# K of the first unit and V of the first two units as eight block products, with the block sums of Wk and Wv made later

## The diff under test

The product of K for unit 0 and those of V for units 0 and 1 are made of the raw blocks of x and of the weights, eight products each (`blocks`), without the four sums. The low parts of the raw blocks of Wk and Wv come first; the sums `t1`, `t3`, `t2`, `n4` are made afterwards, in place in the buffers of the raw blocks, those of Wk before K of unit 1, those of Wv in units 1 and 2. Three raw blocks of Wv's second half are loaded again for that. Results leave the banks by one addition (`k_block`, with the bias) or one ScalarE copy (`v_block`). The x tiles of unit 0 come in halves. The work for Wq starts at unit 2, slot 4 instead of unit 1, and that for Wo is put into units 6 and 7; slabs for the absolute sums use a third buffer at first.

```diff
@@ -66,6 +66,7 @@
...
+W_RAW = ("q11", "q12", "q21", "q22")
+W_SLOT = {"q11": 0, "t2": 1, "t3": 2, "q12": 2, "t1": 3, "q21": 4, "n4": 5, "q22": 6}
+W_PROD = ("q11", "t2", "t3", "t1", "q21", "n4", "q22")
+W_HALVES = ([(w, p, n) for w in "kv" for n in W_RAW for p in (0, 1)] +
+            [("k", p, n) for n in ("t2", "t3", "t1", "n4") for p in (0, 1)] +
+            [("v", 0, n) for n in ("t1", "t2", "n4", "t3")] + [("v", 1, n) for n in ("t2", "t3", "t1", "n4")])
+W_SUMS = ([("k", p, n) for n in ("t1", "t3", "t2", "n4") for p in (0, 1)] +
+          [("v", p, n) for p in (0, 1) for n in ("t1", "t3", "t2", "n4")])
...
+BLOCKS = (("11", "q11", 0), ("21", "q11", 1), ("11", "q12", 2), ("21", "q12", 3),
+          ("12", "q21", 0), ("22", "q21", 1), ("12", "q22", 2), ("22", "q22", 3))
...
+WQ_FIRST = 20
...
+    def x_block(w, a):
+        t, c = (xa, xb)[int(a[0]) - 1][w % 2], 4 * (int(a[1]) - 1)
+        lo = xk[:] if a == "21" else xlo[:, {"11": 0, "12": 4, "22": 5}[a], :, :]
+        return cut(t, "p c (t two) -> p c t two")[:, c:c + 4, :, 1], lo
...
@@ -508,24 +597,26 @@
             e.dma_start(out=rb[u % 2][:], in_=x1bd[tb, :, :]).then_inc(d_rb[u % 2], 16)
             e.dma_start(out=ra[u % 2][:], in_=x1bd[ta, :, :]).then_inc(d_ra[u % 2], 16)
 
-        for n in ("q11", "q12", "q22", "q21"):
-            for p in range(2):
-                load_quarter(wkT, p, n, d_wkq[4 * p + ("q11", "q12", "q21", "q22").index(n)])
-            if n == "q11":
-                load_x(0)
+        load_half_x(0, 0)
+        load_first("k", "q11", 0)
+        load_half_x(1, 0)
+        load_first("k", "q11", 1)
+        load_first("k", "q12", 0)
+        load_first("k", "q12", 1)
+        load_half_x(0, 1)
+        load_first("k", "q21", 0)
+        load_half_x(1, 1)
+        load_first("k", "q21", 1)
+        load_first("k", "q22", 0)
+        load_first("k", "q22", 1)
         e.dma_start(out=bk_r[:], in_=bkd[None, :].broadcast_to([128, D])).then_inc(d_bkvq, 16)
+        for n in W_RAW:
+            load_first("v", n, 0)
+            load_first("v", n, 1)
         e.dma_start(out=b1_c[:], in_=b1d[:, :]).then_inc(d_b1o2, 16)
-        for n in ("q11", "q12", "q22", "q21"):
-            load_quarter(wvT, 2, n, d_wvq[("q11", "q12", "q21", "q22").index(n)])
+        e.wait_ge(d_xa[1], 16)
+        e.wait_ge(d_xb[1], 16)
         load_x(1)
-        e.wait_ge(v_wt, n_sum(2, 1))
-        load_quarter(wvT, 3, "q12", d_wvq[1])
-        load_quarter(wvT, 3, "q22", d_wvq[3])
-        e.wait_ge(v_wlo, n_half(2, 0))
-        load_quarter(wvT, 3, "q11", d_wvq[0])
-        e.wait_ge(v_wlo, n_half(2, 4))
-        e.wait_ge(v_wt, n_sum(2, 3))
-        load_quarter(wvT, 3, "q21", d_wvq[2])
         load_gam(0)
         load_gam(1)
...
@@ -546,15 +637,18 @@
                     load_slab("q", q, q % 2, slab_src(q // 2 + NJ * (q % 2)))
                 continue
             for slot in range(8):
-                if slot == 4:
-                    for k in wo_chunks(m)[2:]:
-                        load_slab("wo", k, k % 2, woT[k, :, :])
-                if slot == 6:
-                    if m < 4:
-                        load_slab("wq", m, 0, wqT[m, :, :])
-                        load_slab("wq", m, 1, wqT[m + 4, :, :])
-                    for k in wo_chunks(m + 1)[:2]:
-                        load_slab("wo", k, k % 2, woT[k, :, :])
+                if m == 1 and slot == 7:
+                    e.wait_ge(v_wlo, n_half("v", 0, "t1"))
+                    load_quarter("v", 1, "q12", wagain["q12"], d_wvq[1])
+                    e.wait_ge(v_wlo, n_half("v", 0, "n4"))
+                    load_quarter("v", 1, "q22", wagain["q22"], d_wvq[3])
+                    load_quarter("v", 1, "q21", wagain["q21"], d_wvq[2])
+                if 2 <= m <= 5 and slot == (3 if m == 2 else 2):
+                    load_slab("wq", m - 2, 0, wqT[m - 2, :, :])
+                    load_slab("wq", m - 2, 1, wqT[m + 2, :, :])
+                for k in WO_LOAD.get((m, slot), ()):
+                    load_slab("wo", k, k % 2, woT[k, :, :])
                 for g in gams(m, slot):
...
+        def blocks(w, wt, name, base, counter):
+            for k, (a, n, bank) in enumerate(BLOCKS):
+                hi, lo = x_block(w, a)
+                if w == 0 and k in (0, 1, 4, 5):
+                    e.wait_ge(v_xl, {0: 1, 1: 2, 4: 3, 5: 4}[k])
+                elif k == 1:
+                    e.wait_ge(v_xl, n_xl(2))
+                if w == 1 and k == 0:
+                    e.wait_ge(v_kva, 3)
+                s = W_SLOT[n]
+                for c in range(4):
+                    if c % 2 == 0 and w == 0 and a[0] == "1":
+                        e.wait_ge(v_wlo, n_half(name, c // 2, n))
+                    out = PB[base + bank][:, :]
+                    adds = k >= 4
+                    e.matmul(out, hi[:, c, :], wt[:, s, 0, c, :], start=(k < 4 and c == 0), stop=False,
+                             skip_group_check=adds)
+                    e.matmul(out, hi[:, c, :], wt[:, s, 1, c, :], start=False, stop=False, skip_group_check=adds)
+                    last = e.matmul(out, lo[:, c, :], wt[:, s, 0, c, :], start=False, stop=(c == 3),
+                                    skip_group_check=adds)
+                if k:
+                    last.then_inc(counter, 1)
...
+        blocks(0, wkT_, "k", 0, t_k)
+        blocks(0, wvT_, "v", 4, t_x)
+        for m in range(1, NM):
...
@@ -933,8 +1058,11 @@
                     e.transpose(p7[0:1, 128:256], absps[:, 72:73], ident[:]).then_inc(t_gam, 1)
                 if i == 4 and m == NS:
                     k_sums(0)
-            for i in range(7):
-                v_product(m, i)
+            if m == 1:
+                blocks(1, wvT_, "v", 4, t_x)
+            else:
+                for i in range(7):
+                    v_product(m, i)
         for n in range(NM):
...
+        def v_block(m, k):
+            e.wait_ge(t_x, 7 * m + 4 + k)
             if m:
                 e.wait_ge(t_kv, m)
-            e.activation(vp[1][:].rearrange("p (a b) -> p a b", b=129)[:, 0:4, 0:128], 
-                         p4[:, :].rearrange("p (a b) -> p a b", b=128), AF.Identity).then_inc(s_v11, 1)
+            e.activation(v_heads(1 - k % 2, k // 2), PB[4 + k][:, :].rearrange("p (a b) -> p a b", b=128),
+                         AF.Identity).then_inc(s_v11, 1)
 
...
+        for w in "kv":
+            for n in W_RAW:
+                w_hi(w, 0, n)
+                w_hi(w, 1, n)
         k_exp(0, 0)
         k_exp(0, 1)
+        v_block(0, 0)
+        v_block(0, 1)
+        w_hi("k", 0, "t2")
+        w_hi("k", 1, "t2")
+        v_block(0, 2)
+        w_hi("k", 0, "t3")
+        w_hi("k", 1, "t3")
+        v_block(0, 3)
+        w_hi("k", 0, "t1")
+        w_hi("k", 1, "t1")
+        k_start(1)
         side(0, 7)
-        for m in range(1, NM):
+        w_hi("k", 0, "n4")
+        w_hi("k", 1, "n4")
+        for slot in range(4):
+            side(1, slot)
+        k_exp(1, 0)
+        k_exp(1, 1)
+        for slot in range(4, 7):
+            side(1, slot)
+        w_hi("v", 0, "t1")
+        w_hi("v", 0, "t2")
+        v_block(1, 0)
+        w_hi("v", 0, "n4")
+        w_hi("v", 0, "t3")
+        v_block(1, 1)
+        v_block(1, 2)
+        v_block(1, 3)
+        side(1, 7)
+        for m in range(2, NM):
             side(m, 0)
             k_start(m)
             side(m, 1)
+            if m == 2:
+                w_hi("v", 1, "t2")
+                w_hi("v", 1, "t3")
+                w_hi("v", 1, "t1")
+                w_hi("v", 1, "n4")
             side(m, 2)
             side(m, 3)
             k_exp(m, 0)
...
+        def w_sum(w, p, n):
+            second = w == "v" and p == 1
+            if n == "t1":
+                q12 = wagain["q12"] if second else wbuf[w, p, "q12"]
+                e.wait_ge(v_wlo, n_half(w, p, "q12"))
+                if second:
+                    e.wait_ge(d_wvq[1], 32)
+                e.tensor_tensor(wbuf[w, p, "t1"][:], q12[:], wbuf[w, p, "q11"][:], op=OP.subtract).then_inc(v_wt, 1)
+            elif n == "t3":
+                e.wait_ge(v_wlo, n_half(w, p, "q22"))
+                if second:
+                    e.wait_ge(d_wvq[3], 32)
+                e.wait_ge(v_wt, n_sum(w, p, "t1"))
+                t = wbuf[w, p, "t3"]
+                e.tensor_tensor(t[:], wbuf[w, p, "t2"][:], t[:], op=OP.subtract).then_inc(v_wt, 1)
+            elif n == "t2":
+                e.wait_ge(v_wt, n_sum(w, p, "t3"))
+                t = wbuf[w, p, "t2"]
+                e.tensor_tensor(t[:], t[:], wbuf[w, p, "t1"][:], op=OP.subtract).then_inc(v_wt, 1)
...
-        def w_lo(p, i):
-            n = ("q11", "t2", "q12", "t1", "q21", "t2", "q22")[i]
-            c = 2 * (p % 2)
-            w = (wkT_, wvT_)[p // 2]
-            e.wait_ge(s_wh, n_half(p, i))
-            e.tensor_tensor(w[:, i, 1, c:c + 2, :], wtmp[p][n][:], w[:, i, 0, c:c + 2, :],
+                e.wait_ge(v_wlo, n_half(w, p, "q21"))
+                if second:
```

(349 more changed lines are left out.)

185 lines of the change are left out of this document (80 added, 105 removed).

## What the kernel has to compute

```python
def attn(x, Wq, bq, Wk, bk, Wv, bv, Wo, bo):        # x: 16 x 2048 x 1024, float32
    q, k, v = (heads(x @ W.T + b) for W, b in ((Wq, bq), (Wk, bk), (Wv, bv)))   # 16 heads of 64
    q, k = exp(q - max(q, -1)), exp(k - max(k, -1))
    kv = einsum('bhsd,bhse->bhde', k, v)
    denom = einsum('bhqd,bhd->bhq', q, sum(k, axis=2)) + 1e-06
    y = einsum('bhqd,bhde->bhqe', q, kv) / denom[..., None]
    return y @ Wo.T + bo
def ffn(x, W1, b1, W2, b2):                          # W1: 4096 x 1024
    quantize = lambda W: clip(round(W / (mean(abs(W)) + 1e-5)), -1, 1)
    return relu(x @ quantize(W1).T + b1) @ quantize(W2).T + b2
x = layernorm(x + attn(x, ...))
x = layernorm(x + ffn(x, ...))
```

## The kernel as it stood

| | before |
|---|---|
| measured, median of 3 (lowest to highest) | 3016.87 us (3012.75 to 3268.26) |
| profiled execution, device time | 3012.26 us |
| its span, slowest core (core 2) | 3010.4 us |
| spans of the 8 cores | 2994.9 to 3010.4 us |
| mean granted TensorE clock, core 2 | 0.989 |
| TensorE (PE) busy | 2919.7 us, 97% |
| VectorE (DVE) busy | 2123.3 us, 71% |
| ScalarE (ACT) busy | 897.8 us, 30% |

### Profiler output for the unedited kernel

One profiled execution on the slowest core, in us unless ns is written; L12 is line 12 of the kernel. 1 busy time (PEld: TensorE's weight loads), 2 busy tenths in 40 slices (PEclk: granted clock), 3 DMA queues, 4 the chain that ended last, 5 costly groups with the idle time before them and its releaser, 6 DMA issues.

```text
span 3010.4 us, 48805 instructions; the slowest of 8 cores (2994.9 to 3010.4 us)
## 1 busy us (share of the span) xinstructions
PE 2919.7 (97%) x17460; PEld 1727.9 (57%) x17460; DVE 2123.3 (71%) x2693; ACT 897.8 (30%) x1523; POOL 487.0 (16%) x465
## 2 busy tenths in 40 slices
PE   4999999998999999999999999999999999999998
PEld 1455445554455444455888888888864444444443
DVE  8776688887877777775576666666558767676763
ACT  4344401001343333334444443334311111111112
POOL 0110023331121111112111111111121112121111
PEclk8999999999999999999999999999999999999999
DMA  5666623337133332324644344543543333343331
GB/s 147 204 200 219 222 84 109 102 119 227 57 112 117 108 119 84 101 83 133 215 156 153 120 158 155 162 136 129 200 175 126 126 140 128 124 154 112 140 126 42
DMA packets 174604, 415.80 MB, mean 138 GB/s; under 512 B 12368, under 2 KB 94304, under 8 KB 164384
## 3 DMA queue, kind: packets, MB, share of 16 engines
q1 hardware_dynamic: 135328, 269.27, 27.6%
q0 software_dynamic: 39040, 143.42, 13.5%
HBM read 268.98 MB, written 143.66 MB: 137 GB/s over the span
## 4 chain that ended last, share of the span: by engine, by line
PE 91%; DVE 3%; DMA 3%; issue 2%; ACT 1%; SPq 0%; DVEq 0%; ACTq 0%; POOL 0%; POOLq 0%
PE p L919 13%; PE p L918 13%; PE p L873 13%; PE p L875 13%; PE p L667 9%; PE p L669 9%; PE p L670 9%; PE p L737 2%; PE p L813 2%; PE p L816 2%; PE p L817 2%; PE p L814 2%; PE p L818 2%; PE p L815 2%; DMA xb<-xfm 1%
## 5 line engine op out<-in xcount | busy, mean ns | idle before, releaser
L873 PE MATMUL p<-boph,w1s 128*128 128x256 bf16 x3584 | 786.3, 273 | 6.6 <-DVE bopl L1794 5.1
L875 PE MATMUL p<-bopl,w1s 128*128 128x256 f16 x3584 | 786.3, 273 | 0.0
L873 PEld LDWEIGHTS p<-boph,w1s 128*128 128x128 fp8e4 x3584 | 351.5, 98 | 50.1 <-issue 8.8
L875 PEld LDWEIGHTS p<-bopl,w1s 128*128 128x128 fp8e4 x3584 | 351.5, 98 | 41.4
L919 PE MATMUL p<-w2b,lS 128*128 128x512 fp8e4 x768 | 291.1, 379 | 0.0
L918 PE MATMUL p<-w2b,fS 128*128 128x512 fp8e4 x768 | 291.1, 379 | 0.0
L918 PE MATMUL p<-w2b,fA 128*128 128x512 fp8e4 x512 | 194.0, 379 | 0.0
L919 PE MATMUL p<-w2b,lA 128*128 128x512 fp8e4 x512 | 194.0, 379 | 0.0
L1827 DVE TENSOR_TENSOR lA<-fA 128x2048 f16<-128x2048 f32 x48 | 139.8, 2912 | 61.9 <-DMA fA<-hd 61.8
L1827 DVE TENSOR_TENSOR lS<-fS 128x2048 f16<-128x2048 f32 x64 | 169.3, 2646 | 4.8
L670 PE MATMUL p<-wkT_,xlo 128*128 128x512 bf16 x448 | 172.5, 385 | 0.0
(11 more groups left out here) (310 smaller groups left out, 5861.4 us busy)
## 6 DMA issues: line engine op xcount, KB each, us to landing
hd<-st POOLq DMA_DIRECT2D x128, 512.0 KB, 5.4
fA<-hd SPq DMA_DIRECT2D x64, 1024.0 KB, 6.8
xa<-xfm SPq DMA_DIRECT2D x32, 512.0 KB, 6.0
xb<-xfm SPq DMA_DIRECT2D x32, 512.0 KB, 7.2
gsl<-w1r SPq DMA_DIRECT2D x32, 512.0 KB, 5.2
gsl<-w2r SPq DMA_DIRECT2D x32, 512.0 KB, 5.6
wsl<-w1r SPq DMA_DIRECT2D x32, 512.0 KB, 3.4
xt<-xtm SPq DMA_DIRECT2D x32, 512.0 KB, 3.4
```

What stands on the lines that cost most here:

```text
L873: e.matmul(bank[:, 0:256], w1s[:, j, i, c, :], boph[g % 2][:, i, c, :], start=(not adds and c == 0), stop=False, skip_group_check=adds)
L875: last = e.matmul(bank[:, 0:256], w1s[:, j, i, c, :], bopl[g % 2][:, i, c, :], start=False, stop=(c == 3), skip_group_check=adds)
```

## Expected

TensorE was taken to be starved of operands in the first two units and full behind them. 25 us of idle time plus 8 of clock less 7 for added matmuls gave 26 us off, predicted 2990 us, range 2978 to 3007.

## On the chip

Change in run time: -0.85%.

The kernel after takes 2990.45 us (median of 6 runs; the kernel before, on the same chip, 3015.61 us), 25 us less. The ratio is 0.9915 with a 95% interval of 0.9893 to 0.9936. The profiled execution took 2990.26 us, its slowest core is again core 2, with a span of 2988.6 us. By the two profiled executions the difference is 22 us (3012.26 and 2990.26), and the spans of the 8 cores are 22.5 us shorter on their mean; the rest of the 25 us lies within the scatter of the kernel before (3008 to 3031 us, and one run of 3268).

What follows compares the result with a forecast made beforehand.

Steps and rivals of the forecast that it cites:

- operands that TensorE waits for: First two of 16 units: TensorE is starved by the making of operands on VectorE; behind that it is full.
- 41 us of idle time becomes 16: First 130 us: TensorE's idle time falls to 16 us, 6 of it left behind the start; 25 us won.
- TensorE starts near 10 us instead of 16.5: Start of unit 0: first product needs one piece of Wk and half of x, so TensorE starts near 10 us.
- The clock wins 8 us more: First 130 us: 13 us were lost to a lower clock; steadier feeding should leave about 5, winning 8.
- 36 more matmuls cost 7 us: The three products made from raw blocks: 12 more matmuls each, 36 in all, costing 7 us.
- Everything behind 130 us simply moves earlier: Behind 130 us: TensorE is full there, so the 26 us won come off the end.
- The other side: Units 1 and 2: sums, reductions and reloads pile up on VectorE, most idle time returns, 3024 us; no separate chance given.

## Looking back

### Why the prediction was right

The prediction said 2990 us, within 2978 to 3007; the kernel took 2990.45 us, a ratio of 0.9915 (0.9893 to 0.9936) to the kernel before. The mechanism, operands that TensorE waits for, was right. That the number is met to half a microsecond is luck. The sum was 25 us of idle time and 8 of clock less 7 for added matmuls, 26 us; read from core 2 these are 23.5, 6.2 and 7.8, which gives 21.9 us, and that core's span is 21.8 us shorter (3010.4 and 2988.6). The 3 us more between the medians lie within the scatter of the kernel before (3008 to 3031 us).

**The main cause.** TensorE no longer waits for the block sums of Wk and Wv and for the low parts of these sums. Before, unit 0 needed 44 half pieces from VectorE (16 sums and 28 low parts), one every 1.14 us, and TensorE was idle 41.0 of the first 130 us on core 2. Now it needs 16 raw low parts, which follow the transfers, and TensorE runs from 11.3 to 54.4 us without a gap; its idle time in the first 130 us is 17.5 us. That the place of this work is what pays was shown directly for Wk: with the 16 pieces of VectorE for its sums (8 sums, 8 low parts; ScalarE's high parts with them) moved back in front of the raw pieces of Wv, and nothing else changed, TensorE got 14 us of new idle time and the mean span of the cores was 10 to 11 us longer, about half of the 22.5 us that the change had won. The other half, what is due to the pieces of Wv and to the raw start of K, was not run by itself; cutting out all sums of the old kernel made its spans 11.5 us shorter on the four cores that could be compared, cutting them out of the new one 5.2 us on all eight.

**"41 us of idle time becomes 16."** Right: 17.5 us, of which 11.3 before the first product (10 were said) and 6.2 behind it (6 were said).

**"TensorE starts near 10 us instead of 16.5", counted in full.** The start came as said, and counting it in full was a weak step. With the x tiles loaded together the first product stood 2.7 us later, and the third product of K of unit 1 ended at the same time (the next matmuls started at 66.6 and 66.7 us, all means of 8 cores). In the new kernel's chain that ends last, on core 2, the path does not go through the blocks: the last raw piece of Wv lands at 41.3 us, VectorE then takes k's reductions and six sums, and the low part of x comes at 57.2 us. By that chain a delay reaches the end only where it is longer than the idle time in front of unit 1, 3.8 us on core 2; what a longer one costs isn't shown.

**"The clock wins 8 us more."** As book-keeping it is a little less, as a cause much less. At full clock a matmul of 512 columns starts 0.216 us behind the last (mean of 130 to 330 us, core 2), one of the short matmuls of exp(k) with v 0.112 us. The 352 and 32 of the kernel before would take 79.5 of their 89.05 us, so 9.5 were lost. The prediction said 13, since its rate, 203 in 40 us, is from a stretch with twice the share of short ones. The 473 and 64 of the kernel after would take 109.2 of their 112.5 us, so 3.3 are lost now, and 6.2 are won. What the clock is worth was run: with idle matmuls put into the waits of the old kernel the granted clock in the first 72 us was 0.98 instead of 0.83, the ratio was 0.9994 (0.9982 to 1.0007), and the mean span was 2.1 us shorter. A product that runs at the lower of the two clock levels while the next operand is still being made only turns waiting into busy time: up to the end of the last long wait, 64.8 us before and 64.9 with idle matmuls, nothing was won. Only the matmuls of V behind that wait, which wait for nothing more, gained 1.8 us. So of the 8 us about 2 are the clock's own, and the rest is the wait for operands under another name. Adding both terms was still right, since idle time and time lost at the low clock together are elapsed time. The Trainium skill, "Perfetto Trace Analysis", section "Matmul Optimizations", says that the engine scales its power with use and that matmuls should be issued back to back. The clock in the rows agrees, 0.83 with gaps and 0.98 without; here it paid about 2 us.

**"36 more matmuls cost 7 us."** Right in size: 36 at 0.216 us are 7.8 us. But the 24 of unit 0 are run beside VectorE's chain. Only the 12 of V of unit 1, 2.6 us, lie where TensorE is full.

**"Everything behind 130 us simply moves earlier."** Nearly. 23.4 us of lead were there when unit 1 had run its added matmuls (26.0 at the third product of its K, less 2.6), 18.5 at the first product with Wq, 21.2 when the second half of the network began, and 22.5 in the mean span. On core 2 the loss is mostly a wait of 5.6 us behind ScalarE, which had waited 10.1 us for a slab of W2 near 331 us; on other cores it was less, and on four of them absent. Why that transfer was late wasn't tried. The pieces for Wq, from 135 us on, did hide: in 130 to 170 us VectorE is busy 29.87 of 40 us and TensorE 40.00. The sums of Wv do not fall there, as was said, but sooner, their last low part at 122 us, and they hid nearly: TensorE waited for VectorE 1.1 us near 107 and 1.0 us near 124 us.

**The other side.** The pile-up on VectorE that would have made the change slower did take place, but small: 6.2 us of idle time came back in units 1 and 2, not the most part of 41.

The Trainium skill, "Perfetto Trace Analysis", section "Optimization Strategies", says that when the matmul engine is idle for others, those engines that block the critical path are to be optimized. The runs agree, and sharpen it: VectorE was hardly less busy in the first 170 us (129.74 us after, 135.07 before), and what helped was the order of its pieces.

### What to carry to other kernels

When a scheme that saves products needs operands made first, use the plain products while the kernel starts, and make the operands beside them: 36 plain matmuls of 0.216 us bought some 22 us here. Before an early start or a better clock is counted as a gain, follow the chain that ends last past the next unit: what only fills a wait is worth nothing (2.7 us of later start cost nothing on the mean of the cores, and of the 8 us counted for a clock of 0.98 instead of 0.83 about 2 were there). Here a low clock cost time only behind the last long wait. Where several terms of a sum are forms of one wait, say so, and price the wait.

### What was not expected of the hardware

The clock fell again behind a short gap: in the kernel after TensorE ran 43 us without a pause, was idle for 3.8 us on core 2, and the matmuls from 58.9 to 61.9 us started 0.43 us apart, those from 62.5 us on 0.22 us apart. The row of that stretch, 60 to 66 us, has a clock of 0.81:

```profile
60.00:66.00 6.00, 6.00 (x24) 2.46 (x23) 6.00 (x7) 3.26 (x5) 0.00 (x0) 0.81 0.00 0
```

The other cores of the same execution show both outcomes. Cores 4 and 6, with gaps of 3.7 and 3.2 us, have 0.87 and 0.83 in that row; cores 0, 1, 3, 5 and 7, with gaps of 1.6 to 2.3 us, have 1.00. The fall cost little: from the first product of unit 1 to the matmuls of exp(k) with v it is 9.5 us on core 2 and 9.2 us on core 1, where TensorE kept the clock but waited 1.0 us for a piece of Wk. With the start delayed the longest of these gaps was 1.0 us on core 4, and its clock was 1.00 in 50:60 and in 60:70 us. No run changed the gap alone.
